# Two graph layers on one core: ACT issues the first row's gate store and loads, later loads move in the queue, and x gets six buffers

### What is the reference?

```python
x_norm = layernorm(x, g_in, b_in)
logits = x_norm @ Wn + bn
gate = one_hot(argmax(softmax(logits + gumbel)))[:, 1]      # gumbel from u
view2 = (adj * gate[:, None] * gate[None, :]) @ x_norm      # layer 0
fg = sigmoid(concat([x_norm, view2]) @ Wg + bg)
fused = fg * (x_norm @ W1 + b1) + (1 - fg) * (view2 @ W2 + b2)
x1 = layernorm(x + layernorm(fused + x, g_out, b_out))
h = hyperbolic_linear(x1, weight, bias)                     # layer 1
xt = logmap0(h)
s = adj @ xt
out = layernorm(x1 + project(expmap0(relu(logmap0(project(expmap0(s)))))))
```

### Which lines change?

The x chunks of the opening have six buffers in place of three (three are rows of PART), and the loads of chunks 0 to 5 are all issued at the start. ACT, not SyncE, issues the store of the gates and, after the second half of row 1 is split, the three loads of row 0's epilogue. The loads of later rows' epilogues move from tile 10 of a row to tile 0 of the next, the stores of x1 from tile 0 to tile 3. Row 0's epilogue events come two halves later (OPENING). In the opening some instructions of ACT and DVE change places, and TensorE issues fewer of the matmuls that only keep it occupied.

```diff
+OPENING = 2
...
-        XIN = (XR, FU, GB)
+        XIN = (XR, FU, GB, PART[:, 3, :], PART[:, 4, :], PART[:, 5, :])
...
-                    out.setdefault(2 * NCH * c + after[c > LATE], []).append((event, c))
+                    out.setdefault(2 * NCH * c + after[c > LATE] + (OPENING if c == 1 else 0), []).append((event, c))
...
@@ SyncE @@
-                if n == 16:
-                    sp.wait_ge(S["gate_rows"], 1)
-                    sp.dma_start(gate_dram.rearrange("c (t p) -> (c t) p", p=P), GATET[:, :]).then_inc(S["gate_stored"], 16)
-                if n == 17:
-                    sp.wait_ge(S["gate_stored"], 16)
-                    for i in range(3):
-                        sp.wait_ge(S[f"xnt_stored{i}"], 16 * (NCH // 3))
-                    load_front(0)
-                if c >= 2 and c <= NCH + 1 and k == 0:
+                if c >= 2 and c <= NCH + 1 and k == 3:
                     store_x1(c - 2)
-                if 1 <= c < NCH and k == 10:
-                    load_front(c)
+                if 2 <= c <= NCH and k == 0:
+                    load_front(c - 1)
...
@@ ACT @@
             def load_x(k):
-                wait_n(act, "pre_y", BLK * (k - 2))
-                act.dma_start(XIN[k % 3][:, :], x[k * P:(k + 1) * P, :]).then_inc(S[f"xin{k % 3}"], 16)
+                wait_n(act, "pre_y", BLK * (k - 5))
+                act.dma_start(XIN[k % 6][:, :], x[k * P:(k + 1) * P, :]).then_inc(S[f"xin{k % 6}"], 16)
...
-            for k in range(3):
+            for k in range(6):
                 load_x(k)
+
+            def load_first_front():
+                act.wait_ge(S["gate_stored"], 16)
+                for i in range(3):
+                    act.wait_ge(S[f"xnt_stored{i}"], 16 * (NCH // 3))
+                act.dma_start(GB[:, :], gate_dram[0:1, :].partition_broadcast(P)).then_inc(S["epi_in"], 16)
+                act.dma_start(XNT[:, :], xnt_dram[0:P, :]).then_inc(S["epi_in"], 16)
+                act.dma_start(XR[:, :], x[0:P, :]).then_inc(S["epi_in"], 16)
...
             gumbel_ln(1)
+            transposed(0)
             act.wait_ge(S["const"], 1)
             a.activation(JUNK[:, 0:1], NHALF[:, 0:1], ACT.Exp)
-            load_x(3)
-            transposed(0)
             store_xnt(0)
             normalize(1)
             gate_exp(0)
-            load_x(4)
...
             a.activation(GATET[:, :], PS[0:NB, 7, 0:P], ACT.Copy).then_inc(S["gate_rows"], 1)
+            act.wait_ge(S["gate_rows"], 1)
+            act.dma_start(gate_dram.rearrange("c (t p) -> (c t) p", p=P), GATET[:, :]).then_inc(S["gate_stored"], 16)
...
                     a.activation(RM[:, :], PS[:, 4, 0:P + 1], ACT.Copy).then_inc(S["rm_ready"], 1)
+                    load_first_front()
...
@@ DVE @@
             stats_pre(1)
+            stats_pre(2)
             neg_mean_pre(1)
...
-            stats_pre(2)
             dve.wait_ge(S["gumbel"], 1)
...
@@ TensorE @@
             rows_and_logits(0)
-            keep_clock(3)
+            keep_clock(1)
             transposes(1)
-            keep_clock(3)
+            keep_clock(2)
             rows_and_logits(1)
-            keep_clock(3)
```

More of the change, by code:

```diff
@@ L220, in build @@
                 "ld0", "ld1", "ld2", "ld3", "ld4", "ld5", "hi", "lo", "used",
-                "xin0", "xin1", "xin2", "urow", "norm_vecs", "weights", "vecs", "const", "ident_ready",
+                "xin0", "xin1", "xin2", "xin3", "xin4", "xin5", "urow", "norm_vecs", "weights", "vecs", "const", "ident_ready",
                 "gum1", "gum2", "gumbel", "pre_v", "pre_rs", "pre_nm", "pre_y", "pre_tr", "pre_xt", "pre_x",
@@ L527, in normalize @@
                 for t in range(BLK):
-                    a.activation(YB[k % 2][:, blk(t)], XIN[k % 3][:, blk(t)], ACT.Identity,
+                    a.activation(YB[k % 2][:, blk(t)], XIN[k % 6][:, blk(t)], ACT.Identity,
                                  bias=NMP[:, k % 3, t:t + 1], scale=RSP[:, k % 3, t:t + 1]).then_inc(S["pre_y"], 1)
@@ L591, in _ @@
             gate_exp(1)
-            load_x(5)
             for k in range(NCH):
@@ L721, in stats_pre @@
             def stats_pre(k):
-                dve.wait_ge(S[f"xin{k % 3}"], 16 * (k // 3 + 1))
+                dve.wait_ge(S[f"xin{k % 6}"], 16 * (k // 6 + 1))
                 wait_n(dve, "pre_rs", k - 2)
-                stats(XIN[k % 3], MVP[:, k % 3, :, :], VP[:, k % 3, :], "pre_v")
+                stats(XIN[k % 6], MVP[:, k % 3, :, :], VP[:, k % 3, :], "pre_v")
             def neg_mean_pre(k):
```

### What did one profiled run look like?

The page is one execution under the profiler, slowest core; times in us unless marked ns, Lnnn a source line. Parts: engine busy times, 40 slices in busy tenths (PEclk is TensorE's granted clock), DMA queues, the critical chain, the costliest instruction groups (busy, mean ns, idle before and its releaser), DMA issues.

```text
span 957.3 us, 12597 instructions
## 1 busy us (share of the span) xinstructions
PE 916.5 (96%) x4060; PEld 719.6 (75%) x4060; DVE 788.3 (82%) x1781; ACT 679.2 (71%) x1214; POOL 228.8 (24%) x201
## 2 busy tenths in 40 slices
PE   8898998999999999999999999998899999999993
PEld 4454776877888878888888888886677878778773
DVE  3677789999989799869686785869899898999886
ACT  5675686878767577747566465666778989789873
POOL 2210202111111111101020010111100664484473
PEclk9999999999999999999999999999999999999997
DMA  6988596876959586957666485566799999999980
GB/s 262 357 286 318 211 425 244 342 298 274 361 210 374 196 338 234 331 200 289 234 241 243 177 288 196 203 258 234 271 361 350 420 378 417 371 414 410 396 324 33
DMA packets 51825, 281.72 MB, mean 294 GB/s; under 512 B 6528, under 2 KB 8496, under 8 KB 20656
## 3 DMA queue, kind: packets, MB, share of 16 engines
q1 hardware_dynamic: 46432, 271.48, 74.3%
q10 hardware_dynamic: 5328, 9.44, 2.6%
HBM read 271.44 MB, written 9.46 MB: 293 GB/s over the span
## 4 chain that ended last, share of the span: by engine, by line
PE 65%; DVE 21%; DMA 4%; ACT 4%; POOL 3%; issue 3%; POOLq 0%; SPq 0%; DVEq 0%; ACTq 0%
PE PS L1030 19%; PE PS L1032 19%; PE PS L1031 19%; DVE AL L760 5%; DVE XGL L760 3%; DVE XTL L760 3%; POOL r_rs L456 2%; PE PS L1127 2%; PE PS L1123 2%; PE PS L1028 2%; DMA FU<-in_x_dram 1%; DVE BS L709 1%; DMA A<-in_adjT_dram 1%; ACT FULL L549 1%; PE PS L1137 1%
## 5 line engine op out<-in xcount | busy, mean ns | idle before, releaser
L563 ACT ACTIVATE AH<-A 128x1024 fp32r<-128x1024 f32 x247 | 252.7, 1057 | 114.7 <-PE PS L1032 90.3
L760 DVE TENSOR_TENSOR AL<-A,AH 128x1024 fp32r<-128x1024 f32 x247 | 294.2, 1218 | 38.1 <-ACT AH L563 36.9
L1030 PE MATMUL PS<-AH,XGH 128*128 128x512 f32 x344 | 139.1, 404 | 4.3 <-DVE AL L760 4.2
L760 DVE TENSOR_TENSOR XGL<-A,XGH 128x1024 fp32r<-128x1024 f32 x113 | 132.3, 1216 | 2.5 <-ACT XGH L563 2.4
L1032 PE MATMUL PS<-AH,XGL 128*128 128x512 f32 x344 | 134.2, 390 | 0.0
L1031 PE MATMUL PS<-AL,XGH 128*128 128x512 f32 x344 | 134.0, 389 | 0.0
L563 ACT ACTIVATE XGH<-A 128x1024 fp32r<-128x1024 f32 x113 | 112.8, 1055 | 12.9 <-DMA A<-in_adjT_dram 11.2
L1030 PE MATMUL PS<-AH,XTH 128*128 128x512 f32 x290 | 114.8, 396 | 3.9 <-DVE AL L760 3.9
L1032 PE MATMUL PS<-AH,XTL 128*128 128x512 f32 x290 | 113.0, 389 | 0.0
L1031 PE MATMUL PS<-AL,XTH 128*128 128x512 f32 x290 | 112.9, 389 | 0.0
L456 POOL TENSOR_TENSOR r_rs<-r_v,NHALF 128x4 f32<-128x4 f32 x24 | 44.4, 1848 | 275.9 <-DVE r_v L715 275.9
(11 more groups left out here) (250 smaller groups left out, 1564.9 us busy)
## 6 DMA issues: line engine op xcount, KB each, us to landing
A<-in_adjT_dram SPq DMA_DIRECT2D x243, 1024.0 KB, 7.2
GB<-gate_scratch SPq DMA_DIRECT2D x12, 256.0 KB, 3.7
XNT<-xnt_scratch SPq DMA_DIRECT2D x12, 256.0 KB, 4.1
XR<-in_x_dram SPq DMA_DIRECT2D x12, 256.0 KB, 4.8
x_scratch<-X SPq DMA_DIRECT2D x12, 256.0 KB, 7.6
XR<-in_x_dram ACTq DMA_DIRECT2D x4, 256.0 KB, 6.5
FU<-in_x_dram ACTq DMA_DIRECT2D x4, 256.0 KB, 7.1
GB<-in_x_dram ACTq DMA_DIRECT2D x4, 256.0 KB, 6.0
```

The costliest lines, as they stand in the source:

```text
L563: a.activation(high(m), A[:, n % RING, h * HW:(h + 1) * HW], ACT.Copy).then_inc(S["hi"], 1)
L760: v.tensor_tensor(low(m), A[:, n % RING, h * HW:(h + 1) * HW], high(m).bitcast(F32), ALU.subtract).then_inc(S["lo"], 1)
L1030: p.matmul(acc, hi[:, st], high(m)[:, mv], start=start, stop=False)
```

### How fast was the old version?

| | |
|---|---|
| median of three runs | 958.48 us |
| profiled execution, its own time | 959.11 us |
| span of its records | 957.3 us |
| TensorE busy (matmul) | 916.5 us, 96% |
| VectorE busy | 788.3 us, 82% |
| ScalarE busy | 679.2 us, 71% |
| HBM traffic | 281.72 MB, mean 294 GB/s |

### Did it help?

About level: a run takes 0.34% less time than it did.

The kernel takes 956.53 us against 959.36 us before, medians of 14 runs each. The ratio is 0.9966, with a 95% interval of 0.9953 to 0.9979; it leaves out one run of the kernel after that took 5283.04 us. The kernel is faster by a third of a per cent, where 949.0 us was forecast. The profiled execution took 958.80 us with a span of 957.0 us. That is only 0.3 us less than the profiled execution before (959.11 us), so the traces show less than the medians.

A forecast was written before the change was run, and what follows sets the result against it. The prediction took TensorE to set the kernel's end, running short of work in row 0 and at the start of row 1. Its terms, 5 + 2.5 + 2 = 9.5 us, gave 949.0 us, range 940 to 956 us.

The forecast's parts named there:

- the step between chunks: Row 0: feature chunks pass at a fixed step, the gated blocks starting 5.10 us apart; TensorE waits for them.
- row 1's start: Start of row 1: 2.7 us of products fill TensorE's 4.47 us idle time before the gated block; 2.5 us taken.
- the way to a slower kernel: Opening and eleven rows: ACT's wait for the store stops splits and later front loads land late; 965.5 us, chance 0.08.
- The x buffers: Row 0: six buffers queue the late x load at the start, third chunk's gating near 24 us; 5 us taken.
- The queue places of later rows: Later rows: most of SyncE's 115.5 us wait for the second variance goes, TensorE having lost some 3; 2 us taken.
- The landing of later rows' loads: Eleven rows: later front loads land after they are needed, 1.5 us each; part of the slower case, chance 0.08.
- the sum of 9.5 us: Whole kernel: 5 us from row 0, 2.5 from the start of row 1, 2 from SyncE's shorter wait.

### Why was the prediction wrong?

The main cause of the small gain: row 0's epilogue needs three loads that follow the gate store (the gates GB, the normalized features XNT and the x rows XR), and ACT issued them into a second queue beside the tiles. There XR, the last of them, took 12.41 us to land instead of 6.74. With store and loads given back to SyncE and all else of the change kept, the kernel took 951.87 us, ratio 0.9916 to the kernel before, against 0.9966 with them on ACT. So the choice of issuer cost half a per cent, 4.8 us of 960. With ACT still issuing and only the tiles held back until the loads had landed, XR took 6.2 us and the kernel 953.23 us, ratio 0.9932: 3.3 of the 4.8 us come back by that alone.

Point by point:

- That TensorE runs short in row 0 and at the start of row 1, and that the step between chunks is fixed, held in the main: the step is 5.09 us after, but longer at two chunks, and from row 2 to 795 us the kernel after keeps pace with the kernel before.
- The step that failed is the one on row 1's start: "the gate's store lasts 3.88 us and the XR load 6.74 us after it", with 2.5 us to be won. The durations were carried over from the kernel before, where the loads stood in one queue ahead of the later tiles. In the change they stand beside the tiles: in three microseconds while they were under way the two queues moved 98 and 116 packets, of 8.2 and 1.9 KB, so that the loads got a fifth of the bytes. XR landed 2.1 us later than before (90.68 against 88.59 us), though it was issued 3.6 us sooner. The 2.7 us of products moved ahead of the epilogue were all used up by this; TensorE's hole (its idle time) in front of the epilogue was 4.80 us, where 2.5 us of 4.47 were to be won. With the loads on SyncE the hole was 1.97 us, the 2.5 us forecast. By the ratios, as an estimate: the whole change gained 3.3 us, the x buffers and the queue places alone 2.9 and 2.4, so row 1's start lost about 2 us in place of gaining 2.5.
- That ACT would stand waiting for the store was seen, but only as the way to a slower kernel. It showed as holes of 0.67 and 1.39 us on the splits: ACT issued the store, waited 0.86 us for it to land, and spent 1.3 us issuing the three loads, which the prediction did not name. With the tiles held back a hole of 1.91 us on the splits remained.
- The x buffers, 5 us in the sum, were mis-sized: row 0 ended 3.1 us sooner, and the part alone took 956.67 us, ratio 0.997, 2.9 us. The wait was moved as well as shortened. The start came out as forecast and better (the third chunk's gating at 22.81 us in place of 30.13, forecast near 24), but the prediction took it that this lead would last. Chunk 6's load, issued at 18.38 us on ACT's queue beside the tiles, landed only after 13.50 us, and chunk 10's after 11.97; the steps behind them were 7.54 and 6.42 us in place of about 5.1. That packet-sharing is also what stretched these was argued from the trace and not tried by a run.
- The queue places of later rows, 2 us in the sum, held: alone 957.97 us, ratio 0.9975. Most of the 115.5 us that SyncE waited for the second variance had been covered by the ring of five tiles: with 96 us of it gone, SyncE waited 118 us longer for free tiles.
- The landing of later rows' loads, feared as 1.5 us in each of eleven rows, cost nothing: the distance of the profiled execution to that of the kernel before is 1.63 us in row 2 and still 1.50 us at 795 us.

With the loads on SyncE the sum of 9.5 us would have been near: that kernel gained 8.3 us by the medians. But part of that is luck. Its profiled execution won 1.7 us that the sum does not have, because TensorE was granted its full clock in row 0's epilogue (1.00 over 80 to 100 us, against 0.91 in the kernels before and after, where the lower clock came after the longer holes), and this made up for most of what the x buffers fell short.

Open: between 795 and 860 us, where the tiles run at about 400 GB/s, the profiled executions of the kernel after, of the one with tiles held and of the two with one part alone lose 2 to 3.5 us against that of the kernel before, and more than half or all of it returns by the end; the one with loads on SyncE keeps its distance there. Nothing was tried on that. Nor is it shown why the runs of the kernel after spread from 953.28 to 960.54 us, where those with the loads on SyncE spread from 950.71 to 951.92. The two halves' shift of row 0's epilogue was not run alone; the ratios leave about 2.8 us for it (8.1 us with the loads on SyncE, less 2.9 and 2.4), an estimate that has the clock in it.

### What carries over to other kernels?

A load's time to landing belongs to the queue it stands in and to what else is moving: when a load goes to another engine's queue, look up what the first queue will have in flight then, and compare the bytes per packet of both. A short load that gates the next stage is best put into the queue of the large ones, ahead of them; in a queue of its own, with 2 KB rows beside 8 KB rows, it got about a fifth of the bytes here. And an engine that feeds TensorE is better not the one that waits for a store to land and issues the loads behind it: here it prepared nothing for 2.22 us. When a sum counts on a lead won at the start of a pipeline, look up which later load may end it.

### What did the runs show that was not expected?

- The share of a queue followed its packets' size in the middle of the loads: 0.22 MB against 0.80 MB in the same 3 us, with 116 packets against 98. At the end of the XR load it was 75 packets against 246.
- Of the six kernels only the whole change with the loads on SyncE kept TensorE at its full granted clock over 80 to 100 us (1.00): row 0's epilogue took 5.55 us there, against 7.24 us before and after, at 0.91.
- XR took 7.30 us at the head of SyncE's queue, 6.2 us on ACT's queue with the tiles held, and 12.41 us on ACT's queue with tiles beside it, all issued within 1.1 us of each other in their executions.
- The gate store of 24 KB needs 3.4 to 3.9 us to land whichever engine issues it, and was not shortened by anything here.
